# Second-layer attention logits as 32-row array tiles of two heads, sixteen units per batch

### Which function is being tuned?

```python
q, k, v = (qkv[0], qkv[1], qkv[2])                       # b h t 16
logits = jnp.einsum('bhqd,bhkd->bhqk', q, k) / SCALE
dist = jnp.abs(pos[None, :] - pos[:, None])
alpha = jax.nn.softplus(decay_alpha)
logits = logits - alpha[:, None, None] * dist[None]
attn = jax.nn.softmax(logits, axis=-1)
out = jnp.einsum('bhqk,bhkd->bhqd', attn, v)
```

### What was edited?

- `kb` holds K twice, masked by the parity of the head (656 columns per batch and buffer in place of 2,624), in one GpSimd operation in place of two.
- A unit is one half, one tile of queries and two neighbouring heads. Its matmul has 328 columns and uses only the 32 rows of these two heads, at `tile_position=(32 * i, 0)`. There are sixteen units per batch.
- TensorE issues the logits of two units one after the other, on neighbouring 32-row tiles and into banks 4 and 5, and then two units' transposes.
- The ring has eight buffers of two heads, moved into the space that `kb` leaves; the transposes run four units behind the logits.
- The other work is placed at new units of the longer loop.

```diff
-        ring = [carve(3, T) for i in range(4)]
...
-        kb = [ednf[:, i * KC * HH * T:(i + 1) * KC * HH * T].rearrange("p (c h t) -> p c h t", c=KC, h=HH) for i in range(2)]
+        kb = [ednf[:, i * KC * 2 * T:(i + 1) * KC * 2 * T].rearrange("p (c k t) -> p c k t", c=KC, k=2) for i in range(2)]
+        ring = [ednf[:, FFC * GN + i * 2 * T:FFC * GN + (i + 1) * 2 * T].rearrange("p (k t) -> p k t", k=2) for i in range(8)]
...
-        UNITS1 = [(half, t, n, min(3, HH - n)) for half in range(KC) for t in range(NT) for n in range(0, HH, 3)]
+        UNITS1 = [(half, t, i) for half in range(KC) for t in range(NT) for i in range(HH // 2)]
         NU1 = len(UNITS1)
+        RING = 8
+        LAG = 4
...
             def logits1(b, p, u):
-                half, t, n, w = UNITS1[u]
+                half, t, i = UNITS1[u]
+                rows = slice(32 * i, 32 * i + 32)
                 if u == 0:
                     pe.wait_ge(s_q1, 2 * b + 2)
-                if u % (NU1 // 2) == 0:
-                    pe.wait_ge(s_kb, 2 * b + half + 1)
+                    pe.wait_ge(s_kb, b + 1)
                 since(pe, s_min, NU1 * b + u - 1)
-                mm(bank[4 + u % 2][0:TT, 0:w * T], q1[p][:, half, t * TT:(t + 1) * TT], kb[p][:, half, n:n + w, :],
-                   start=True, stop=True).then_inc(s_sps, 1)
+                mm(bank[4 + u % 2][0:TT, 0:2 * T], q1[p][rows, half, t * TT:(t + 1) * TT], kb[p][rows, half, :, :],
+                   start=True, stop=True, tile_position=(32 * i, 0)).then_inc(s_sps, 1)
...
-                for u in range(NU1):
+                for u in range(0, NU1, 2):
                     logits1(b, p, u)
-                    if u >= 2:
-                        turn_probs(b, u - 2)
-                    elif not first:
-                        turn_probs(b - 1, NU1 - 2 + u)
+                    logits1(b, p, u + 1)
+                    for w in (u - LAG, u + 1 - LAG):
+                        if w >= 0:
+                            turn_probs(b, w)
+                        elif not first:
+                            turn_probs(b - 1, NU1 + w)
...
             def least(b, u):
-                half, t, n, w = UNITS1[u]
+                half, t, i = UNITS1[u]
                 dve.wait_ge(s_sps, NU1 * b + u + 1)
-                since(dve, s_ptps, NU1 * b + u - 3)
+                since(dve, s_ptps, NU1 * b + u - RING + 1)
...
-                for half in range(KC if b else 0):
-                    g.tensor_tensor(kb[p][:, half, :, :], ksb1[:, half:half + 1, :].to_broadcast([P, HH, T]),
-                                    hmask[:, :].unsqueeze(2).to_broadcast([P, HH, T]), ALU.mult).then_inc(s_kb, 1)
+                if b > 0:
+                    g.tensor_tensor(kb[p], ksb1.unsqueeze(2).to_broadcast([P, KC, 2, T]),
+                                    parity[:, :].unsqueeze(1).unsqueeze(3).to_broadcast([P, KC, 2, T]), ALU.mult).then_inc(s_kb, 1)
```

More of the change, by code:

```diff
@@ L75, in early_fusion_kernel @@
         hmask = sb("hmask", [P, HH])
+        parity = sb("parity", [P, 2])
         cmask = sb("cmask", [TT, 2, CH], i32)
@@ L350, in _ @@
                 sp.dma_start(dst, a[src]).then_inc(s_wf, 16)
-            for dst, src in ((arow, "alpha"), (b1c, "b1"), (b2c, "b2")):
+            for dst, src in ((arow, "alpha"), (b1c, "b1"), (b2c, "b2"), (parity, "parity")):
                 sp.dma_start(dst[:, :], a[src]).then_inc(s_l1c, 16)
@@ L704, in _ @@
             pe.wait_ge(s_w1in, 64)
-            pe.wait_ge(s_l1c, 16 * 7)
+            pe.wait_ge(s_l1c, 16 * 8)
             def turn1(b):
@@ L758, in turn_probs @@
                 for kt in range(NT):
-                    for i in range(w):
-                        last = nc.tensor.transpose(bank[6 + u % 2][0:TT, (kt * w + i) * TT:(kt * w + i + 1) * TT],
-                                                   ring[u % 4][0:TT, i, kt * TT:(kt + 1) * TT], ident[0:TT, 0:TT])
+                    for j in range(2):
+                        last = nc.tensor.transpose(bank[6 + u % 2][0:TT, (kt * 2 + j) * TT:(kt * 2 + j + 1) * TT],
+                                                   ring[u % RING][0:TT, j, kt * TT:(kt + 1) * TT], ident[0:TT, 0:TT])
                 last.then_inc(s_ptps, 1)
@@ L828, in step1 @@
                     if not first:
-                        if u == 3:
+                        if u == 4:
                             mix1(b - 1, 1 - p, 1)
-                        elif u == 5:
+                        elif u == 6:
                             sums1(b - 1)
-                        elif u == 7:
+                        elif u == 8:
                             project_out1(b - 1, 0)
-                        elif u == 8:
+                        elif u == 10:
                             project_out1(b - 1, 1)
@@ L839, in step1 @@
                             turn1(b + 1)
-                        elif u == 6:
+                        elif u == 8:
                             keys1(b + 1)
-                        elif u == 9:
+                        elif u == 12:
                             queries1(b + 1)
-                        elif u == 11:
+                        elif u == 14:
                             values1(b + 1, 0)
                             values1(b + 1, 1)
-                    if u == 10:
+                    if u == 12:
                         if first:
@@ L878, in ff_up @@
                 last.then_inc(s_fups, 1)
-            turn_probs(B - 1, NU1 - 2)
+            turn_probs(B - 1, NU1 - 4)
+            turn_probs(B - 1, NU1 - 3)
             pe.wait_ge(s_min, NU1 * B - 1)
             ff_up(0)
+            turn_probs(B - 1, NU1 - 2)
             turn_probs(B - 1, NU1 - 1)
@@ L1177, in keys1 @@
                 act.wait_ge(s_k1ps, b + 1)
-                since(act, s_kb, 2 * b)
+                since(act, s_kb, b)
                 for o in range(KC):
@@ L1195, in probs @@
                 act.wait_ge(s_min, NU1 * b + u + 1)
-                for i in range(w):
-                    col = t * HEADS + half * HH + n + i
-                    ins = acte(ring[u % 4][0:TT, i, :], ring[u % 4][0:TT, i, :], ACT.Exp, scale=-1.0,
+                for j in range(2):
+                    col = t * HEADS + half * HH + 2 * i + j
+                    ins = acte(ring[u % RING][0:TT, j, :], ring[u % RING][0:TT, j, :], ACT.Exp, scale=-1.0,
                                bias=mn[:, col:col + 1], accum_out=rsum[p][:, col:col + 1])
@@ L1205, in probs_turned @@
                     return
-                half, t, n, w = UNITS1[u]
+                half, t, i = UNITS1[u]
                 act.wait_ge(s_ptps, NU1 * b + u + 1)
-                if u in (1, 7):
+                if u % (NU1 // 2) == 1:
                     since(act, s_pv1, 2 * b + half - 1)
-                nc.scalar.copy(pT[half][0:TT, :, n:n + w, t * TT:(t + 1) * TT],
-                               bank[6 + u % 2][0:TT, 0:NT * w * TT].rearrange("p (k h q) -> p k h q", k=NT, h=w)).then_inc(s_pt[1], 1)
+                nc.scalar.copy(pT[half][0:TT, :, 2 * i:2 * i + 2, t * TT:(t + 1) * TT],
+                               bank[6 + u % 2][0:TT, 0:NT * 2 * TT].rearrange("p (k h q) -> p k h q", k=NT, h=2)).then_inc(s_pt[1], 1)
             def sums1(b):
@@ L1219, in step1 @@
                 for u in range(NU1):
-                    if u >= 3:
-                        probs_turned(b, u - 3)
+                    if u >= LAG + 1:
+                        probs_turned(b, u - LAG - 1)
                     elif not first:
-                        probs_turned(b - 1, NU1 - 3 + u)
+                        probs_turned(b - 1, NU1 - LAG - 1 + u)
                     probs(b, p, u)
                     if not first:
-                        if u == 5:
+                        if u == 8:
                             sums1(b - 1)
-                        elif u == 10:
+                        elif u == 13:
                             norm4(b - 1)
-                    if u == 0 and not (first or second):
+                    if u == 2 and not (first or second):
                         turned4(b - 2)
                     if not final:
-                        if u == 2:
+                        if u == 3:
                             norm1(b + 1)
-                        elif u == 4:
+                        elif u == 6:
                             turned1(b + 1)
-                        elif u == 6:
+                        elif u == 10:
                             keys1(b + 1)
-                        elif u == 9:
+                        elif u == 14:
                             queries1(b + 1, 1 - p)
@@ L1248, in _ @@
             act.wait_ge(s_nqb, 1)
-            act.wait_ge(s_l1c, 16 * 7)
+            act.wait_ge(s_l1c, 16 * 8)
             norm1(0)
@@ L1260, in _ @@
             step1(B - 1, 1, final=True)
+            probs_turned(B - 1, NU1 - 5)
             probs_turned(B - 1, NU1 - 3)
@@ L1458, in _ @@
             logits(B - 1)
-            dve.wait_ge(s_l1c, 16 * 7)
```

(47 more changed lines are left out.)

### What does the profiler show before the change?

One profiled execution on the slowest core, in us unless ns is written; L12 is line 12 of the kernel. 1 busy time (PEld: TensorE's weight loads), 2 busy tenths in 40 slices (PEclk: granted clock), 3 DMA queues, 4 the chain that ended last, 5 costly groups with the idle time before them and its releaser, 6 DMA issues.

```text
span 742.4 us, 13663 instructions
## 1 busy us (share of the span) xinstructions
PE 585.0 (79%) x4288; PEld 385.5 (52%) x4289; DVE 405.8 (55%) x1254; ACT 351.2 (47%) x1008; POOL 316.5 (43%) x245
## 2 busy tenths in 40 slices
PE   5048998888976781049999984899999799987993
PEld 3034555555544550026666653465666576665772
DVE  0045747677644762015444426778777577757742
ACT  1045544544422893013333321886788578757420
POOL 4016413444400888668500039778877751301000
PEclk9667979999997886569999997999999899999997
DMA  3365000000018312142222111001011100000001
GB/s 120 108 250 212 1 19 20 19 18 16 10 30 327 112 32 39 37 154 77 71 71 71 57 43 25 19 21 25 9 27 29 30 0 9 11 10 10 2 28 45
DMA packets 33727, 41.08 MB, mean 55 GB/s; under 512 B 14086, under 2 KB 28586, under 8 KB 33036
## 3 DMA queue, kind: packets, MB, share of 16 engines
q1 hardware_dynamic: 21388, 34.94, 13.9%
q0 software_dynamic: 12288, 5.52, 3.5%
HBM read 24.61 MB, written 11.37 MB: 48 GB/s over the span
## 4 chain that ended last, share of the span: by engine, by line
PE 52%; DVE 12%; issue 9%; POOL 9%; ACT 4%; DMA 3%; DVEq 0%; ACTq 0%; POOLq 0%; SPq 0%
POOL routed_in L1865 8%; PE bank L645 8%; PE bank L751 6%; PE bank L480 5%; PE bank L662 4%; PE bank L909 4%; PE bank L760 3%; PE bank L876 3%; ACT eup L1198 2%; DVE eup L1641 2%; PE bank L504 2%; PE bank L810 2%; PE bank L789 2%; PE bank L654 1%; PE bank L492 1%
## 5 line engine op out<-in xcount | busy, mean ns | idle before, releaser
L1198 ACT ACTIVATE eup<-eup,mn 82x164 f32<-82x164 f32 x256 | 107.7, 422 | 45.9 <-DVE mn L1641 45.7
L751 PE MATMUL bank<-edn,eup 128*82 128x492 f32 (+1 forms) x192 | 88.4, 543 | 4.5 <-DVE mn L1641 4.5
L1641 DVE CUSTOM_DVE_ANT_0 eup<-bank,qb 82x164 f32<-82x164 f32 x256 | 70.5, 320 | 36.7 <-PE bank L751 29.6
L1865 POOL DMA_INDIRECT routed_in<-x2w,slot x32 | 61.3, 1917 | 57.7 <-issue 57.7
L1878 POOL DMA_INDIRECT tiles<-routed_out,slot x32 | 45.5, 1421 | 83.2 <-DMA routed_out<-tiles 74.4
L760 PEld LDWEIGHTS bank<-ident,eup 82*82 82x82 f32 x512 | 44.6, 121 | 55.0 <-issue 34.5
L480 PE MATMUL bank<-qb,eup 128*82 128x328 f32 (+1 forms) x192 | 70.5, 474 | 1.2 <-DVE eup L1370 0.7
L1833 POOL TENSOR_TENSOR eup<-eup 128x82 f32<-128x82 f32 (+3 forms) x32 | 19.4, 635 | 115.9 <-DVE eup L1341 115.9
L645 PE MATMUL bank<-eup,tiles 128*128 x336 | 62.7, 335 | 0.4 <-issue 0.4
L760 PE MATMUL bank<-ident,eup 82*82 82x82 f32 x512 | 53.3, 237 | 5.9 <-ACT eup L1198 4.1
L1370 DVE COPY_PREDICATED eup<-cmask,bank 41x328 f32<-41x328 int32 x64 | 33.9, 540 | 26.8 <-PE bank L480 24.7
(11 more groups left out here) (244 smaller groups left out, 1320.1 us busy)
## 6 DMA issues: line engine op xcount, KB each, us to landing
eup<-in_eup SPq DMA_DIRECT2D x2, 3072.0 KB, 16.0
routed_in<-x2T SPq DMA_DIRECT2D x7, 512.0 KB, 6.1
tiles<-routed_in SPq DMA_DIRECT2D x28, 128.0 KB, 2.1
routed_out<-tiles SPq DMA_DIRECT2D x28, 128.0 KB, 1.7
edn<-in_edn SPq DMA_DIRECT2D x1, 3072.0 KB, 15.4
x2T<-x2Ts SPq DMA_DIRECT2D x16, 164.0 KB, 5.2
x2w<-in_w SPq DMA_DIRECT2D x2, 1024.0 KB, 6.7
x2w<-x2s SPq DMA_DIRECT2D x8, 164.0 KB
```

The costliest lines, as they stand in the source:

```text
L751: mm(bank[4 + u % 2][0:TT, 0:w * T], q1[p][:, half, t * TT:(t + 1) * TT], kb[p][:, half, n:n + w, :], start=True, stop=True).then_inc(s_sp ...
L1198: ins = acte(ring[u % 4][0:TT, i, :], ring[u % 4][0:TT, i, :], ACT.Exp, scale=-1.0, bias=mn[:, col:col + 1], accum_out=rsum[p][:, col:col ...
L1641: ins = v.tensor_tensor_reduce(out=ring[u % 4][0:TT, i, :], in0=bank[4 + u % 2][0:TT, i * T:(i + 1) * T], in1=fade[t][:, half * HH + n + i ...
L1865: g.indirect_dma_start(xs_dram, bass.IndirectOffsetOnAxis(ap=slot[:, k, i:i + 1], axis=0), x2[:, i * D:(i + 1) * D], None).then_inc(s_scat ...
```

### What were the times without the change?

| | |
|---|---|
| time, median of 3 runs | 743.56 us |
| the profiled execution: span (its own time is not listed apart) | 742.4 us |
| busy in the span | PE 585.0 us (79%), DVE 405.8 (55%), ACT 351.2 (47%), POOL 316.5 (43%) |
| chain that ended last | PE 52%, DVE 12%, issue 9%, POOL 9%, ACT 4%, DMA 3% |
| PE L751 (the logits), in section 5 of the page | 88.4 us busy, x192 |

### What was expected?

TensorE was taken to set the pace of the second layer's attention at 23.9 us per batch, with ScalarE and VectorE close behind. At 21.6 us per batch, 8 x 2.3 = 18 us less gave 725 us, range 711 to 742.

### Did it help?

The kernel now needs 9.6% more time.

The change made the kernel slower: 822.94 us (median of four runs, 814.92 to 830.26) against 746.05 us (742.74 to 750.34). The ratio is 1.096, 95% interval 1.084 to 1.109. Some executions show a lower clock and a longer time than others of the same kernel; every ratio in this document compares the undisturbed executions alone, and every median is over all of them.

A forecast was written before the change was run, and what follows sets the result against it.

The forecast's parts named there:

- TensorE sets the pace; the columns don't change; the gain can only come from overlap: Second layer's attention: TensorE busy 24.39 of 25 us, streamed columns unchanged, so gain needs two neighbouring row tiles running at once.
- A pair of row tiles takes about 0.65 us, 3.6 us less per batch: Logits: 8.8 us per batch before; eight overlapping pairs, changes of tiling included, were to take 5.2 us.
- TensorE's work shrinks from 23.9 to 20.3 us: TensorE's time per batch in the second layer's attention, if it alone counted, after the 3.6 us saved on logits.
- ScalarE and VectorE close behind limit the gain, 21.6 us per batch: Second layer's attention: ScalarE about 20.4 us and VectorE 18.1 us per batch, with only two logits banks, allow 21.6 us.
- GpSimd's masks shrink from 4.7 to about 1.2 us per batch, off the path: GpSimd's masking of K in the second layer's attention: 4.7 us falling to about 1.2 us per batch, not limiting.
- The strongest way to the other side: no overlap and costly changes of tiling, 752 us: Logits row tiles don't overlap; sixteen tiling changes and longer VectorE lockstep add 8 us; slower by over 1% given 0.09.

### Why was the prediction wrong?

The forecast was 725 us (711 to 742), faster. Measured were 823 us. The change lost about 10% to two causes of about the same size, and they add up: at its new places the side work (the pieces of other batches between the units) made TensorE wait, and with the 32-row tiles TensorE ran much of the stage at half clock. Four kernels separate the two:

| logits matmul | side work as in the change | side work moved apart |
|---|---|---|
| all 128 rows | 1.056 (795.88 us) | 1.015 (757.76 us) |
| 32-row tiles | 1.096 (822.94 us) | 1.058 (789.57 us) |

The ratios are to the kernel before. Each difference of two of them is good to about 2 points (hundredths of the time before).

**The places of the side work** cost 4.0 points with 128 rows (1.056 - 1.015) and 3.8 with 32-row tiles (1.096 - 1.058). The change rescaled twelve units to sixteen and put several pieces into the same unit on two or three engines. TensorE then waited in the middle of a batch for a chain of VectorE and ScalarE. With 128 rows, a batch lasted 31.5 us with the change's places and 26.1 us with the pieces moved apart. TensorE was idle for 5.3 us of the first and 2.2 us of the second; the rest of the gain is in its busy time, 26.25 against 23.88 us at clocks of 0.95 and 1.00.

**The 32-row tiles** cost 4.0 points with the change's places (1.096 - 1.056) and 4.3 with the others (1.058 - 1.015), although they leave TensorE less to do. They cost the clock. With the side work moved, the granted clock in the stage was 0.99 with 128 rows and 0.76 with 32, at a busy share of TensorE of 92% and 93%. With the tiles kept and never adjacent, TensorE was busy for 98% and the clock was 0.62, so neither the overlap nor waits for other engines are needed for it (the busy time counts some 0.3 us per unit more than in the kernel before, which may not be streaming). With one extra matmul per pair the clock was 0.79 where that matmul had 128 rows and 0.67 where it had 32. The loss of clock is large enough for the loss of time. By an estimate from these figures, a mean of 0.76 is half clock for 48% of a stage of 235 us. At full clock those 113 us of work would take up to 56 us less. The tiles by themselves save about 14 us (1.8 us per batch, see the steps below), so up to 42 us of loss would be left; measured between the two kernels were 32 us. Why 32-row work holds the clock less well stays open.

The last 1.5 points (units of two heads in pairs, ring and lag) are not settled: the interval 0.999 to 1.031 reaches no change. The trace shows where they would lie. A batch of that kernel lasts 26.1 us against 23.9 us before, and TensorE waits 2.2 us of it for ScalarE's copies of the turned probabilities.

The steps of the prediction, one by one:

- *TensorE sets the pace; the columns don't change; the gain can only come from overlap.* Right.
- *A pair of row tiles takes about 0.65 us, 3.6 us less per batch.* The mechanism was right and the size was half: a pair took 0.74 us at full clock, against 1.11 us for two matmuls of all 128 rows in the same order. But the eight transposes behind the pair took 0.71 us in place of 0.57 us. So a pair saves 0.37 - 0.14 = 0.23 us, and a batch 1.8 us in place of 3.6 us. The Trainium skill's "TensorE: Matmul & The Clock Gate", section "Measured speedup vs the span model", gives a speedup of 3.07 for four row tiles of 512 columns. The trace agrees that row tiles run at once; for two of 328 columns in f32 it shows 1.11/0.74 = 1.5.
- *TensorE's work shrinks from 23.9 to 20.3 us.* **This is the step that failed first.** It took the full clock of the kernel before for granted. A pair at half clock lasts 1.32 us, and the rest of the work of TensorE lengthens with it. The value product is the gauge: 1.25 us at full clock (at 598.99 us), and 2.35 us in the same batch (at 612.61 us) once the clock had fallen. Three stretches, each of another kernel, show how differently the clock falls and comes back. In the kernel before it fell after TensorE had been idle, and it was back at 0.99 in the stretch after the one in which TensorE was busy without a gap. The columns are start and end, length, TensorE's busy time (with the number of matmuls), the clock, the DMA share and GB/s:

```profile
584.00:588.00 4.00, 1.34 (x10) 1.00 0.23 54
588.00:592.00 4.00, 2.71 (x17) 0.66 0.20 56
592.00:596.00 4.00, 4.00 (x32) 0.50 0.05 16
596.00:600.00 4.00, 4.00 (x43) 0.99 0.00 0
```

With the change's order but logits of all 128 rows it did the same, down after a stretch in which TensorE was mostly idle and back soon after:

```profile
574.00:576.00 2.00, 0.62 (x5) 1.00 0.00 0
576.00:578.00 2.00, 2.00 (x11) 0.55 0.00 0
578.00:580.00 2.00, 2.00 (x11) 0.60 0.00 0
580.00:582.00 2.00, 2.00 (x15) 1.00 0.00 0
```

In the kernel after it fell while TensorE was busy for 1.97 of 2 us, and it stayed at half while TensorE was busy without a gap:

```profile
606.00:608.00 2.00, 1.97 (x12) 0.74 0.22 47
608.00:610.00 2.00, 1.46 (x12) 0.50 0.05 22
610.00:612.00 2.00, 2.00 (x11) 0.50 0.30 92
612.00:614.00 2.00, 2.00 (x29) 0.50 0.00 0
614.00:616.00 2.00, 2.00 (x22) 0.50 0.00 0
616.00:618.00 2.00, 2.00 (x12) 0.50 0.00 0
618.00:620.00 2.00, 2.00 (x12) 0.50 0.00 0
620.00:622.00 2.00, 2.00 (x6) 0.50 0.00 0
```

The Trainium skill's "TensorE: Matmul & The Clock Gate", section "What's actually happening", says that "the default state is throttled, and activity releases the throttle". The trace before agrees: the clock fell after idle time and came back with work. In the trace after the clock stayed at 0.50 from 610 to 622 us, with TensorE busy for all of it, so there being busy did not release it.

- *ScalarE and VectorE close behind limit the gain, 21.6 us per batch.* **This is the step that failed second.** The busy times were well forecast: with 128 rows and the side work moved apart, ScalarE was busy 19.8 us of a batch (forecast 20.4) and VectorE 18.5 us (forecast 18.1). But it allowed only about one microsecond for waits, and never laid the new places of the side work on the three engines next to each other. With 128 rows TensorE was idle for 5.3 us of a batch at these places, about 4.2 us of it for side work. The batch of the change took 34.5 us, the lower clock included. The diff shows the places: ScalarE's and VectorE's `turned1` both in unit 6; ScalarE's sums, VectorE's `mixed1` and TensorE's projection all in unit 8.
- *GpSimd's masks shrink from 4.7 to about 1.2 us per batch, off the path.* Right: one of 1.28 us.
- *The strongest way to the other side: no overlap and costly changes of tiling, 752 us.* The wrong rival: the tiles overlapped. Its price for the changes of tiling, about 1.0 us per batch together with the longer lockstep, is near the 8 x 0.14 = 1.1 us that the transposes behind the pairs grew by; that this is the change of tiling is argued, not tested. Neither the rival nor the range had a term for the clock.

### What carries over to other kernels?

Before a matmul is packed into smaller tiles of the array, ask what holds the clock. Here a busy TensorE dropped to half clock (0.50 from 610 to 622 us), and that took more than the overlap gave: the tiles save 1.8 us per batch at full clock, yet the kernel lost 4 points. Price the matmuls that stand next to the tiles too. When a software pipeline gets a new number of steps, write the side work of every engine in one table and look for pieces whose maker and user share a step. Here moving several of them apart was worth 4 points. Test the two apart: the new order with the old matmul tells how much of the loss each part makes.

### What did the runs show of the hardware that was not expected?

- The clock was lower with 32-row tiles. With the same order, logits of 128 rows had 0.99 and of 32 rows 0.76, both at a busy share of 92% to 93%; at 98% busy with 32-row logits never adjacent, 0.62. Of two kernels that differ only in the height of one extra matmul per pair, the one with 128 rows had 0.79 and the one with 32 had 0.67.
- Added work did not bring the clock back whole: with one extra matmul of 128 rows and 328 columns per pair, the stage's clock went from 0.70 to 0.79 only, and the kernel became slower (847.83 us against 822.94 us).
- Two neighbouring row tiles of 32 rows and 328 columns in f32 took 0.74 us, where one of 128 rows takes 0.55 us and two 1.11 us. The eight 82x82 transposes behind them took 0.71 us, and 0.57 us behind logits of 128 rows.
